# Attention times V two key tiles a visit, side jobs at two places a tick, output bias added in stage one

## What was changed

V is multiplied for two key tiles a visit (prob_v_pair), in slot 1 of every other tick, and the denominators of a group follow the second kind of visit directly. Side jobs are now at slot 1 or slot 3 of a tick, one O projection of a token tile at a time, and VectorE and ScalarE take what a job leaves in the slot of the job, the low halves of rt and lt one slot later. The transposed leaf probabilities have two buffers. Both gate trees of a batch run in its last group, and the first two lt transposes of a batch now follow in its last tick. The output bias times its gain is added to x in stage one, by GpSimd, for four tiles at once; the sum is stored in DRAM and loaded as the residual, and x of batch 0 is loaded a second time for it. The cuts leave out the matching edits of ScalarE, of the first and last iterations and of the semaphores.

```diff
+    xb_dram = nc.dram_tensor("x_plus_bias", (B, S, D), F32).ap()
...
-        lpT = [sb(f"lpT_{s}", [P, LC, P], F32R) for s in ("hi", "lo")]
+        lpT = [sb(f"lpT_{s}", [P, 2, LC, P], F32R) for s in ("hi", "lo")]
...
         SIDE = {
-            0: [("lt", 2, 0)],
-            1: [("max", 0, 0), ("y", 2, 0), ("lt", 2, 1)],
-            2: [("den", 0, 0), ("y", 2, 1)],
-            3: [("lt", 2, 2)],
-            4: [("y", 2, 2), ("lt", 2, 3)],
-            5: [("max", 0, 1), ("y", 2, 3), ("o", 1, 0)],
-            6: [("den", 0, 1), ("o", 1, 1)],
-            7: [("o", 1, 2), ("o", 1, 3)],
-            9: [("max", 0, 2)],
-            10: [("den", 0, 2), ("rt", 1, 0)],
-            11: [("z", 1, 0), ("rt", 1, 1)],
-            12: [("z", 1, 1), ("rt", 1, 2)],
-            13: [("max", 0, 3), ("z", 1, 2), ("rt", 1, 3)],
-            14: [("den", 0, 3), ("z", 1, 3)],
+            (0, 3): [("y", 2, 0), ("lt", 2, 2)],
+            (1, 3): [("y", 2, 1), ("lt", 2, 3)],
+            (2, 1): [("max", 0, 0), ("pv", 0, 0), ("den", 0, 0)],
+            (2, 3): [("y", 2, 2)],
+            (3, 1): [("y", 2, 3)],
+            (4, 1): [("pv", 0, 1)],
+            (4, 3): [("o", 1, 0)],
+            (5, 3): [("o", 1, 1)],
+            (6, 1): [("max", 0, 1), ("pv", 0, 2), ("den", 0, 1)],
+            (7, 1): [("o", 1, 2)],
+            (8, 1): [("pv", 0, 3)],
+            (8, 3): [("o", 1, 3)],
+            (9, 3): [("rt", 1, 0)],
+            (10, 1): [("max", 0, 2), ("pv", 0, 4), ("den", 0, 2)],
+            (10, 3): [("z", 1, 0), ("rt", 1, 1)],
+            (11, 3): [("z", 1, 1), ("rt", 1, 2)],
+            (12, 1): [("pv", 0, 5)],
+            (12, 3): [("z", 1, 2), ("rt", 1, 3)],
+            (13, 3): [("z", 1, 3)],
+            (14, 1): [("max", 0, 3), ("pv", 0, 6), ("den", 0, 3)],
+            (15, 3): [("lt", 1, 0), ("lt", 1, 1)],
+            (0, 1): [("pv", 1, 7)],
         }
-        RSTD_AT, RN_TICK = {9: 0, 10: 1}, 10
+        OWN_BANK = ("max", "den", "o", "rt", "z", "lt", "y")
+        RSTD_AT, SHIFT_AT = {(8, 1): 0, (9, 3): 1}, {(8, 2): 0, (10, 2): 1}
+        RN_AT = {(9, 0): 0, (10, 0): 1, (11, 0): 2, (12, 0): 3}
         RSTD_TILES = (slice(0, 3), slice(3, 4))
-        SIGMOID_AT = {(13, 2): (1, 0, 0), (13, 4): (1, 0, 1), (14, 0): (1, 0, 2), (14, 1): (1, 0, 3),
-                      (15, 2): (1, 1, 0), (15, 3): (1, 1, 1), (0, 0): (2, 1, 2), (0, 1): (2, 1, 3)}
-        TAKE_SLOT = {"rt": 1, "lt": 1, "o": 1, "z": 0, "y": 1, "max": None, "den": None}
-        HI_ATTN_AT = ((0, 0), (4, 0), (8, 0), (12, 0))
-        LO_ATTN_AT = ((0, 2), (4, 2), (8, 2), (12, 2))
-        def side_at(tick, back, has_next):
+        SIGMOID_AT = {(12, 1): (0, 0), (12, 3): (0, 1), (13, 0): (0, 2), (13, 2): (0, 3),
+                      (14, 0): (1, 0), (14, 2): (1, 1), (14, 3): (1, 2), (15, 1): (1, 3)}
+        NORMALISE_AT = {(2, 3): -1, (6, 3): 0, (10, 3): 1, (14, 3): 2}
+        HI_ATTN_AT = {(3, 0): -1, (9, 0): 0, (11, 0): 1, (15, 0): 2}
+        LO_ATTN_AT = {(3, 1): -1, (9, 1): 0, (11, 1): 1, (15, 1): 2}
...
-            def load_x(b):
-                sp.wait_ge(xn_ready, NT * b)
+            def load_x(b, from_batch=None):
+                if from_batch is None:
+                    sp.wait_ge(xn_ready, NT)
+                else:
+                    sp.wait_ge(xb_stored, 16 * (from_batch + 1))
                 sp.dma_start(x_in[:], x[b].rearrange("(t p) d -> p t d", p=P)).then_inc(x_loaded, 16)
+            def store_xb(b, n):
+                sp.wait_ge(x_biased, n + 1)
+                sp.dma_start(xb_dram[b].rearrange("(t p) d -> p t d", p=P), x_in[:]).then_inc(xb_stored, 16)
...
-                    if n == "q" and has_second:
-                        load_x(b + 2)
+                    if n == "q":
+                        store_xb(b + 1 if has_next else 0, b)
+                    if n == "k" and has_next:
+                        load_x(b + 2 if has_second else 0, b)
...
-                sp.dma_start(res[:, t, :], x[b, t * P:(t + 1) * P, :]).then_inc(res_loaded[t], 16)
+                sp.dma_start(res[:, t, :], xb_dram[b, t * P:(t + 1) * P, :]).then_inc(res_loaded[t], 16)
...
+            def prob_v_pair(b, n):
+                for j in (n % 2 * 2, n % 2 * 2 + 1):
+                    prob_v(b, n // 2, j)
...
-                    if i == 1 and (u or back):
-                        prob_v(*group_of(b, u - 1), (j - 1) % NT)
-                for kind, ago, n in side_at(u, back, has_next):
-                    if kind == "max":
-                        transpose_max(*group_of(b, NT * (n + 1)))
-                    elif kind == "den":
-                        denominators(*group_of(b, NT * (n - 1)))
-                    else:
-                        side_jobs[kind](b - ago, n)
+                    for kind, ago, n in side_at(u, i, back, has_next):
+                        if kind == "max":
+                            transpose_max(*group_of(b, NT * (n + 1)))
+                        elif kind == "den":
+                            denominators(*group_of(b, NT * (n - 1)))
+                        else:
+                            side_jobs[kind](b - ago, n)
...
-            prob_v(last, GB - 1, NT - 1)
-            pe.wait_ge(lnden_done, GB * B - 1)
-            pe.wait_ge(z_taken, NT * last)
+            prob_v_pair(last, 2 * GB - 1)
+            pe.wait_ge(lpT_lo_ready, NT * (last - 1) + 2)
...
+            def low_half(b, kind, t):
+                src = turns.where[kind, t]
+                if kind == "rt":
+                    lo_rt(b, t, src, flat(rnT, 0), flat(rnT, 1))
+                if kind == "lt":
+                    lo_lt(b, t, src, lpT[0][:, t % 2, :, :].rearrange("p k q -> p (k q)"),
+                          lpT[1][:, t % 2, :, :].rearrange("p k q -> p (k q)"))
...
             def tick(b, u, back, has_next, waiting):
                 c, j = u // NT, u % NT
                 ahead = pass_a_unit(b, u, has_next)
-                for t in range(NT):
+                for i in range(NT):
                     if ahead:
-                        row_max(*ahead, t)
-                    side_work(*waiting, t)
-                    if (u, t) in LO_ATTN_AT and (c >= 2 or back):
-                        lo_attn(*group_of(b, u - 2 * NT))
-                    if t == 3 and j == NT - 1 and (c or back):
-                        normalise_attn(*group_of(b, u - NT))
-                    if t == 3 and back and u in RSTD_AT:
-                        shift(b - 1, RSTD_AT[u])
-                    if t == 3:
-                        for kind, ago, m in waiting[1]:
-                            if kind == "o":
-                                x1_statistics(b - ago, m)
-                entries = side_at(u, back, has_next)
-                for kind, ago, n in entries:
-                    turns.take(kind, n)
-                return b, entries
+                        row_max(*ahead, i)
+                    for kind, ago, n in waiting:
+                        low_half(b - ago, kind, n)
+                    if (u, i) in NORMALISE_AT and (NORMALISE_AT[u, i] >= 0 or back):
+                        normalise_attn(*attn_group(b, NORMALISE_AT[u, i]))
+                    if (u, i) in LO_ATTN_AT and (LO_ATTN_AT[u, i] >= 0 or back):
+                        lo_attn(*attn_group(b, LO_ATTN_AT[u, i]))
+                    if back and (u, i) in SHIFT_AT:
+                        shift(b - 1, SHIFT_AT[u, i])
+                    waiting = side_at(u, i, back, has_next)
+                    for kind, ago, n in waiting:
+                        if kind in OWN_BANK:
+                            src = turns.take(kind, n)
+                        if kind == "o":
+                            add_attn(b - ago, n, src)
+                            x1_statistics(b - ago, n)
+                        if kind == "z":
+                            take_z(b - ago, n, src)
+                        if kind == "y":
+                            add_ffn(b - ago, n, src)
+                    waiting = [job for job in waiting if job[0] in ("rt", "lt")]
+                return waiting
...
+            def bias_x(b, first=False):
+                if first:
+                    pool.wait_ge(consts_set, 3)
+                if isinstance(b, int) and b == B - 1:
+                    pool.wait_ge(x_loaded, 16 * (B + 1))
+                else:
+                    pool.wait_ge(xn_ready, NT * b + 2 * NT)
+                nc.gpsimd.tensor_tensor(x_in[:], x_in[:], g_bo[:].unsqueeze(1).to_broadcast([P, NT, D]),
+                                        ALU.add).then_inc(x_biased, 1)
...
                     if back or c:
                         before = (b if c else b - 1, (c - 1) % GB)
                         add_pair(*before, 1)
-                        if back and c == 1:
-                            bias_residual(b - 1, 1)
                         add_all(*before)
-                        if back and c == 1:
-                            bias_residual(b - 1, 2)
```

(127 more changed lines are left out.)

59 lines of the change are left out of this document (9 added, 50 removed).

## What the kernel has to compute

```python
def reference(x, ctx, g_xattn, g_ffn, Wq, bq, Wk, bk, Wv, bv, Wo, bo, fWq, routers, leaf_values, Wout, Wout_b):
    # x, ctx: (8, 512, 512)
    n = layernorm(x)
    q, k, v = heads(n @ Wq.T + bq), heads(ctx @ Wk.T + bk), heads(ctx @ Wv.T + bv)   # (8, 16, 512, 32)
    attn = softmax(einsum('bhqd,bhkd->bhqk', q, k) / sqrt(32))
    x = x + tanh(g_xattn) * (merge(attn @ v) @ Wo.T + bo)
    gate = sigmoid((layernorm(x) @ fWq.T) @ routers.T)                               # 255 nodes
    leaf = leaf_probs(gate)                # product of g or 1-g along the 8 levels: 256 leaves
    return x + tanh(g_ffn) * ((leaf @ leaf_values) @ Wout.T + Wout_b)
```

## The kernel as it stood

| | before |
|---|---|
| median of 3 runs | 1024.63 us |
| profiled execution, own time | 1024.34 us |
| its span in the trace | 1022.6 us |
| TensorE busy | 970.6 us, 95% |
| VectorE busy | 612.4 us, 60% |
| ScalarE busy | 524.4 us, 51% |
| GpSimd busy | 582.9 us, 57% |
| row maximum, line 873 | x512, mean 684 ns |
| exp, line 685 | x512, mean 598 ns |
| pair sums on GpSimd, line 1098 | x64, mean 4592 ns |
| bias onto the residual, line 1107 | x32, mean 1284 ns |

### Its profile

The page is one execution under the profiler, slowest core; times in us unless marked ns, Lnnn a source line. Parts: engine busy times, 40 slices in busy tenths (PEclk is TensorE's granted clock), DMA queues, the critical chain, the costliest instruction groups (busy, mean ns, idle before and its releaser), DMA issues.

```text
span 1022.6 us, 16094 instructions
## 1 busy us (share of the span) xinstructions
PE 970.6 (95%) x4828; PEld 621.2 (61%) x4828; DVE 612.4 (60%) x1068; ACT 524.4 (51%) x993; POOL 582.9 (57%) x281
## 2 busy tenths in 40 slices
PE   3999999999999999999999999999999999999885
PEld 2888888888874444564655555556565465555564
DVE  3644444534357767667586677676757677675252
ACT  5332223223312666487377558548737746755742
POOL 3211011101120889678678768967977876896832
PEclk9999999999998999999999999999999999999997
DMA  7775675667496356334454534463445353530021
GB/s 280 257 246 167 235 255 187 203 247 256 164 272 141 90 127 165 79 90 114 115 125 103 134 82 111 121 139 72 113 126 131 93 134 74 124 92 12 1 83 42
DMA packets 91683, 143.15 MB, mean 140 GB/s; under 512 B 8704, under 2 KB 26752, under 8 KB 91648
## 3 DMA queue, kind: packets, MB, share of 16 engines
q1 hardware_dynamic: 90624, 142.44, 49.6%
q10 hardware_dynamic: 1024, 0.26, 0.1%
HBM read 92.08 MB, written 50.33 MB: 139 GB/s over the span
## 4 chain that ended last, share of the span: by engine, by line
PE 84%; DVE 6%; ACT 5%; issue 3%; DMA 1%; ACTq 0%; POOL 0%; POOLq 0%; SPq 0%; DVEq 0%
PE bank L357 43%; PE bank L441 12%; PE bank L379 11%; PE bank L451 10%; PE bank L351 3%; PE bank L478 3%; DVE rowmax L873 2%; ACT raw L685 2%; DVE res L929 1%; DVE r_stats L934 1%; DMA x_in<-in_x 1%; PE bank L391 1%; DVE aT_lo L923 1%; ACT branch L730 1%; ACT branch L732 1%
## 5 line engine op out<-in xcount | busy, mean ns | idle before, releaser
L873 DVE TENSOR_REDUCE rowmax<-bank 128x1 f32<-128x512 f32 x512 | 334.4, 684 | 185.7 <-PE bank L379 184.2
L685 ACT ACTIVATE raw<-bank 128x512 f32<-128x512 f32 x512 | 285.9, 598 | 178.9 <-PE bank L441 177.3
L1098 POOL TENSOR_TENSOR pair_sum<-raw 128x2048 f32<-128x2048 f32 x64 | 293.9, 4592 | 121.6 <-ACT raw L685 120.9
L441 PE MATMUL bank<-q_stack,k_stack 97*128 97x512 f32 x512 | 227.6, 447 | 8.6 <-ACT raw L685 5.9
L379 PE MATMUL bank<-k_stack,q_stack 96*128 96x512 f32 x512 | 215.5, 422 | 8.6 <-DVE rowmax L873 8.5
L441 PEld LDWEIGHTS bank<-q_stack,k_stack 97*128 97x128 f32 x512 | 96.7, 190 | 154.8 <-ACT raw L685 119.1
L1069 POOL TENSOR_TENSOR cT_lo<-c_in,cT_hi 128x512 fp32r<-128x512 f32 x32 | 42.4, 1357 | 202.5 <-ACT cT_hi L639 202.5
L1103 POOL TENSOR_TENSOR pair_sum<-pair_sum 128x2048 f32<-128x2048 f32 x31 | 142.3, 4589 | 1.9
L451 PE MATMUL bank<-raw,v_sb 128*32 128x512 f32 x1024 | 138.1, 612 | 1.8 <-ACT raw L685 1.5
L379 PEld LDWEIGHTS bank<-k_stack,q_stack 96*128 96x128 f32 x512 | 97.6, 191 | 46.0 <-DVE rowmax L873 31.5
L1107 POOL TENSOR_TENSOR res<-res,g_bo 128x512 f32<-128x512 f32 x32 | 41.1, 1284 | 47.2 <-DMA res<-in_x 47.2
(11 more groups left out here) (122 smaller groups left out, 1563.1 us busy)
## 6 DMA issues: line engine op xcount, KB each, us to landing
q_stack<-qT_split SPq DMA_DIRECT2D x96, 256.0 KB, 4.1
k_stack<-kT_split SPq DMA_DIRECT2D x96, 256.0 KB, 6.2
x_in<-in_x SPq DMA_DIRECT2D x8, 1024.0 KB, 7.8
c_in<-in_ctxT SPq DMA_DIRECT2D x8, 1024.0 KB, 6.1
qT_split<-stage_hi SPq DMA_DIRECT2D x32, 256.0 KB, 5.5
qT_split<-stage_lo SPq DMA_DIRECT2D x32, 256.0 KB, 5.8
kT_split<-stage_hi SPq DMA_DIRECT2D x32, 256.0 KB, 3.7
kT_split<-stage_lo SPq DMA_DIRECT2D x32, 256.0 KB, 4.7
```

The costliest lines, as they stand in the source:

```text
L441: nc.tensor.matmul(bank_b[i % 2][:], k_stack[0:STACK + 1, c, i, j * P:(j + 1) * P], q_stack[0:STACK + 1, c, i, :], start=True, stop=True). ...
L685: nc.scalar.activation(prob[:, j, i * S:(i + 1) * S], bank_b[i % 2][:], ACT.Exp, scale=SCALE).then_inc(exp_done, 1)
L873: nc.vector.reduce_max(rowmax[:, c % 2, 4 * i + t:4 * i + t + 1], bank_a[t % 2][:], AX_X).then_inc(max_taken, 1)
L1098: nc.gpsimd.tensor_tensor(pair_sum[:, h, :], prob[:, 2 * h, :], prob[:, 2 * h + 1, :], ALU.add).then_inc(pair_ready, 1)
```

## A guess before measuring

TensorE was taken to set the attention stage's pace. Net 8 - 4 = +4 us a batch gave +28 over seven batches; less about 3 for the end and 5 for doubt, it predicted 1044 us, 8 in 10 between 1008 and 1063.

## Measured

The kernel now needs 5.9% more time.

The changed kernel took 1084.88 us (median of four runs, 1082.83 to 1087.17) against 1025.41 us for the kernel before (four runs): ratio 1.0587, 95% interval 1.0554 to 1.062. It is 59 us slower. Its profiled execution took 1085.3 us by the span.

The account below looks back on a forecast made before the run.

Parts of the forecast that it names:

- TensorE sets the pace, and two banks are all the lead it has: Attention stage: TensorE hardly waits and may run only two banks ahead of row maxima, 0.68 us each against 0.47 a pair.
- The price of the gaps: 1.7 us behind three O tiles: Attention stage, longer stretches of bare scores: gaps after three O tiles at 1.7 us each.
- Waits behind the other jobs: 0.8 us in five places, 1.5 before tick 15: Attention stage: about 0.8 us each after y, z and transposed tiles (five), 1.5 for the six-pair gap before tick 15.
- Each visit folded away saves 0.33 us: Attention stage: eight V visits disappear and four denominators follow V directly, 12 x 0.33 = 4 us saved a batch.
- net +4 us a batch, with nothing for the clock: Attention stage: 8 us more waiting less 4 saved on visits, +28 us over seven batches with side jobs.
- Five us taken off for doubt, and 3 for the end: Whole kernel: minus 5 us for doubt about the outstanding waits, about 3 saved in the end by earlier lp transposes.
- Stage one costs nothing: Stage one: 8 MB more stores and a 5 us GpSimd add a batch, both under TensorE's work: nothing.
- The other side: Attention stage: longer V-and-denominator visits absorb VectorE's backlog, most of the 32 us is kept, 1000 us; faster 0.23.

## Review

### Why the prediction was right on the side and wrong on the size

The main cause: the single V visit (probabilities times V for one key tile) in slot 1 of every tick was what let VectorE and ScalarE catch up with the scores. Taking V in pairs removes every second one. Done alone, on the kernel before, it costs 33 us (1056.96 against 1023.78 in that comparison), and in the full batches TensorE's waits for row maxima grow from 5.6 to 14.8 us, those for ScalarE's exp from 3.1 to 5.3. Undone alone in the changed kernel, it gives 29 of the 59 us back. The second cause is VectorE's work (add, statistics, aggregation: the tail) set directly behind each O tile, the output projection of one token tile: put back later it gives 23 us. Both undone give 46. In the old schedule, where a V visit follows the O tile after two score pairs, the same tails cost only 3.5. In the changed kernel with V single they still cost 17 (1055.97 us, and 1039.01 with the tails later): 1.3 us a batch of it in tick 8, where four pairs stand between the O tile and the next visit, and 0.6 in tick 5, where two do. So a tail is dear above all where the next visit is far.

Point by point:

- **TensorE sets the pace, and two banks are all the lead it has.** Right. A row maximum takes 0.69 us and a pair of scores 0.47 us, and the waits of TensorE for another engine in a full batch rose from 1.7 to 7.4 us.
- **The price of the gaps: 1.7 us behind three O tiles.** Right. In the changed kernel each of the three slots in question took 1.84 to 1.92 us where 0.47 is the least, 1.4 us each, and the slots just ahead of two of them took 0.75, another 0.3. With the work of VectorE later, two of them fell to 0.57 and 0.58, the third, in tick 9, only to 1.68, for there ScalarE's exp was next in line.
- **Waits behind the other jobs: 0.8 us in five places, 1.5 before tick 15.** Right in sum, but half of it came by another engine. In the full batches 20.5 us of waits were for ScalarE's exp and 16.4 for VectorE's maxima. ScalarE now stands waiting for the denominators in its own order (its idle time before the logarithm rose from 17.3 to 68.6 us in all) and then puts 1.23 us of logarithm and exponential ahead of the next exps.
- **Each visit folded away saves 0.33 us.** The length is right: sixteen narrow matmuls took 1.92 us. But the saving was credited apart from the gap, and pairing was then seen as mostly a gain. In the kernel before, ticks 12 and 13 spent 1.55 + 1.55 us in the two slots with V. With V in pairs and nothing else changed they spend 2.41 + 0.87, and the slots behind are the same: 0.18 more, with all of the 0.33 eaten, in two ticks where neither an O tail nor the clock plays a part. The Trainium skill, page "TensorEngine Tiling (Array Packing)", section "Key Properties", says that a change of tiling mode drains TensorE. The traces agree with a fixed cost at each visit, 0.33 us, but no run here shows that it is a drain.
- **The step that failed: net +4 us a batch, with nothing for the clock.** It measured +7.7 (84.5 to 92.2), and about 3 of the missing 3.7 are the clock, for which the sum had no term. The table below splits a batch by the distances of the starts of TensorE's matmuls, each kind of step priced at what it takes when nothing holds it up (the tenth percentile over all traces). The work shrank by 3.5 us, where the sum had 4; TensorE is held up 8.3 us longer, where the sum had 8; and the steps at the lower clock cost 3.0 more, where it had nothing. The granted clock was 1.00 throughout nearly all of stage two before, and fell twice a batch after, to a mean of 0.57 for 4 us. The loss it makes is 3.4 us a batch (1 - clock, times length), against 0.3. The slot with the O tile in that stretch takes 4.94 us where it took 3.36 with the tails later. When dummy matmuls filled three waits, the loss fell by 0.7 us and the batch by 0.8. The Trainium skill, page "TensorE: Matmul & The Clock Gate", section "What's actually happening", says that activity keeps the clock up and that its share is one of two values. The levels in the traces agree: 0.50 within a fall (693 to 695 us), 1.00 outside.
- **Five us taken off for doubt, and 3 for the end.** The doubt had no row behind it. The last batch was 10.0 us longer where the sum had 4, and the end gave 0.7 where 3 were expected. Of the 41 us between forecast and measurement, the clock is some 21 (3 us in each of seven batches), the doubt 5, the end 2 and the time before stage two 5; the rest is spread over the batches.
- **Stage one costs nothing.** Nearly right. Its batches last 34.6 us in both traces. Before the first score of stage two, each kernel that adds the bias in stage one waits 1.7 to 1.9 us for the keys' load, and the others do not. Another 2.9 us came in its first batch, where matmuls ran at the lower rate (25.1 us against 22.1). The kernel before with V in pairs, whose stage one is the old one, took 23.9 there, so at least part of it is not the change's.
- **The other side** (the backlog is absorbed by the longer visits, 1000 us) did not happen: a visit twice as long every second tick does not help the tick between, as the 33 us of pairing alone show.

Us a batch, mean of the five full ones:

| | work | held up at full clock | lost at the lower clock |
|---|---|---|---|
| before | 77.6 | 6.5 | 0.3 |
| after | 74.1 | 14.8 | 3.3 |
| before, V in pairs | 75.0 | 12.2 | 1.7 |
| after, O tails later | 74.1 | 11.1 | 3.6 |
| after, V single | 76.4 | 10.7 | 0.7 |
| after, V single and O tails later | 76.4 | 8.9 | 0.0 |

Still open is the rest of 14 us between the kernel before and the changed one with V single and the O tails later (1039.01 us). The traces put 3.9 us of it ahead of stage two, 3.5 in the last batch and 0.9 in each of the five full ones; the ScalarE waits there were not tried one by one. Open too is why the clock falls in one place and not in another.

### What to carry to other kernels

Where the fastest engine runs two buffers ahead of slower readers, its other work is not only a cost but the time in which the readers catch up. Before merging such visits to save their fixed cost, count the work of the readers in the longest stretch that is left, their tails included. Here a tail was cheap some slots behind its job or shortly ahead of another visit, and a schedule that leaves TensorE with a busy share a few per cent lower should be priced with the clock as well.

### What the runs showed of the hardware that was not expected

- In the changed kernel the clock fell though the trace shows TensorE waiting for no more than 1.1 us at a time in those batches. It followed a stretch of 4 us in which TensorE was busy for 2.80 us; in the kernel before with V in pairs it followed one wait of 1.75 us. With V single and the tails later, with 4.2 us of waits a batch, it stayed at 1.00.
- So sparse a stretch does not always bring a fall. The kernel before has one with TensorE busy for 2.75 of 4 us, and the clock stayed up behind it (busy time of PE, PEld, DVE, ACT, POOL with instructions, granted clock, DMA share, GB/s):

```profile
681.60:685.60 4.00, 2.75 (x14) 0.93 (x13) 3.69 (x9) 2.29 (x5) 2.91 (x1) 1.00 1.03 237
685.60:689.60 4.00, 4.00 (x19) 1.96 (x20) 3.31 (x9) 2.52 (x6) 2.65 (x1) 1.00 1.02 214
```

- Where the waits were filled or taken away, falls of the clock appeared elsewhere in the batch (ticks 15 and 0). A trace with fewer waits can lose as much to the clock: 3.4 us a batch with 7.4 us of waits and again with 5.0 when only the tails stand later; with V single, 5.1 us of waits go with 0.7 lost.
- Near the start of the changed kernel, matmuls ran at the slower rate (13 in the 4 us from 24 us on, most of them 0.43 us apart, against 20 before) while the granted clock was reported as 1.00. There the distance of the starts is the better witness.
